# Two expert layers on eight cores: the two weight layouts of the up projections taken in another order

**Trace summary.** The page is one execution under the profiler, slowest core; times in us unless marked ns, Lnnn a source line. Parts: engine busy times, 40 slices in busy tenths (PEclk is TensorE's granted clock), DMA queues, the critical chain, the costliest instruction groups (busy, mean ns, idle before and its releaser), DMA issues.

```text
span 247.4 us, 4630 instructions; the slowest of 8 cores (243.4 to 247.4 us)
## 1 busy us (share of the span) xinstructions
PE 231.7 (94%) x1851; PEld 179.7 (73%) x1867; DVE 121.1 (49%) x339; ACT 99.5 (40%) x195; POOL 57.4 (23%) x76
## 2 busy tenths in 40 slices
PE   7998899799989999999999998889999899899994
PEld 3786657388868799999595756785967557669993
DVE  2858758612782531312416349796153343454632
ACT  3633245173086520102425357785244222572112
POOL 5998912600000400069000006270000010000000
PEclk9999999999759999999999999999999999999998
DMA  6999999995000595599896094000000000000000
GB/s 135 262 255 232 241 380 310 340 323 213 3 0 3 133 249 131 137 269 268 222 267 185 1 265 164 3 0 0 3 0 3 0 3 0 3 0 3 0 3 13
DMA packets 9766, 31.03 MB, mean 125 GB/s; under 512 B 1792, under 2 KB 3116, under 8 KB 9520
## 3 DMA queue, kind: packets, MB, share of 16 engines
q1 hardware_dynamic: 9600, 30.14, 43.5%
q10 hardware_dynamic: 144, 0.59, 0.7%
HBM read 30.64 MB, written 0.08 MB: 124 GB/s over the span
## 4 chain that ended last, share of the span: by engine, by line
PE 75%; DVE 13%; ACT 3%; DMA 3%; issue 2%; SPq 1%; DVEq 0%; ACTq 0%
PE ps L1099 9%; PE ps L1119 9%; PE ps L183 7%; PE ps L1104 6%; PE ps L759 5%; PE ps L1328 5%; PE ps L1348 4%; DMA early<-in_pl_w 3%; PE ps L784 3%; PE ps L559 2%; PE ps L1317 2%; PE ps L795 2%; DVE early L402 2%; PE ps L1318 2%; PE ps L1285 1%
## 5 line engine op out<-in xcount | busy, mean ns | idle before, releaser
L183 PE MATMUL ps<-idle 128*128 128x512 bf16 x175 | 46.8, 395 | 2.5 <-POOL idle L1638 1.3
L183 PEld LDWEIGHTS ps<-idle 128*128 128x128 bf16 x191 | 19.3, 103 | 18.4 <-issue 3.2
L178 ACT ACT_TABLE_LOAD x21 | 26.9, 1283 | 1.1 <-PEq L1854 0.7
L1132 ACT ACTIVATE early<-ps 128x408 f32<-128x408 f32 (+2 forms) x18 | 7.6, 423 | 41.7 <-PE ps L1104 41.6
L1191 DVE TENSOR_TENSOR ht<-early,ps 128x408 f32<-128x408 f32 (+2 forms) x18 | 8.5, 471 | 30.9 <-ACT early L1132 30.1
L1099 PE MATMUL ps<-xm,big_w 128*128 128x102 f32 (+1 forms) x192 | 22.5, 267 | 0.0
L1099 PEld LDWEIGHTS ps<-xm,big_w 128*128 128x128 f32 (+1 forms) x192 | 22.0, 182 | 0.1
L1119 PE MATMUL ps<-big_w,ht 128*128 128x192 f32 (+1 forms) x96 | 19.7, 343 | 0.0
L1408 POOL CAST soft_w_high<-big_w 97x1536 fp32r<-97x1536 f32 x4 | 5.8, 1462 | 59.3 <-PE ps L1306 37.7
L1119 PEld LDWEIGHTS ps<-big_w,ht 128*128 128x128 f32 (+1 forms) x96 | 15.2, 189 | 1.8 <-DVE ht L1191 0.3
L384 POOL TENSOR_SCALAR early<-ident,vec 96x96 f32<-96x96 f32 x27 | 14.3, 549 | 2.1 <-DMA ident<-in_ident 2.1
(11 more groups left out here) (252 smaller groups left out, 412.8 us busy)
## 6 DMA issues: line engine op xcount, KB each, us to landing
big_w<-in_m_up SPq DMA_DIRECT2D x8, 768.0 KB, 20.4
big_w<-in_soft_w SPq DMA_DIRECT2D x8, 576.0 KB
big_w<-in_m_down SPq DMA_DIRECT2D x8, 384.0 KB, 21.2
big_w<-in_m_up SPq DMA_DIRECT2D x8, 288.0 KB, 5.9
attn_w<-in_a_k SPq DMA_DIRECT2D x2, 576.0 KB, 12.1
big_w<-in_m_down SPq DMA_DIRECT2D x8, 144.0 KB, 7.2
attn_w<-in_m_shared_up SPq DMA_DIRECT2D x1, 1152.0 KB, 8.1
rows<-in_rows SPq DMA_DIRECT2D x1, 872.5 KB
```

The costliest lines, as they stand in the source:

```text
L178: act.activation(warm[:, c:c + 1], eps[:, :], fn)
L183: pe.matmul(ps[:, bank, :], idle[:, 0:128], idle, start=True, stop=True)
```

**Old kernel.**

| what | value |
|---|---|
| median of 3 runs | 248.31 us (247.91 to 250.64) |
| the profiled execution's own time | 249.21 us |
| its span on the slowest core | 247.4 us |
| spans of the 8 cores | 243.4 to 247.4 us |
| TensorE busy (PE) | 231.7 us, 94% |
| TensorE weight loads (PEld) | 179.7 us, 73% |
| VectorE / ScalarE busy | 121.1 us / 99.5 us |
| share of the chain that ended last: full parts L1099, halves L1104, down L1119 | 9%, 6%, 9% |
| window 84.4 to 118.6 us (layer 1): PE busy | 34.20 of 34.20 us |

**Computes.**

```python
# layer 1: 8 experts, hidden width 512, the best expert only
for e in range(8):
    oe = silu(xe @ w1[e]) * (xe @ w2[e]) @ w3[e]          # w1, w2: 192 x 512, w3: 512 x 192
    out = out + where(mask_e, oe, 0.0)
# layer 3: 8 experts, hidden width 192, top 2, and a shared expert of hidden width 768
g = silu(einsum('bsd,edh->bseh', x, w_gate))
u = einsum('bsd,edh->bseh', x, w_up)
routed = einsum('bse,bsed->bsd', dense_g, einsum('bseh,ehd->bsed', g * u, w_down))
shared = silu(x @ ws_gate) * (x @ ws_up) @ ws_down
return alpha * shared + (1.0 - alpha) * routed
```

**Modification.** Experts are taken in pairs. The even one issues its full part, then its halves; the odd one its halves, then its full part. The down projection of the last expert of the pair in front stands between the full part and the halves of the even one, and that of the even one stands behind the pair. The flags that start and stop an accumulation and the signals that a projection is complete move with the part that now comes first or last.

```diff
--- before.py
+++ after.py
@@ -1093,24 +1093,38 @@
                 pe.wait_ge(c.loaded[e], c.arrived[e])
                 if e >= 2:
                     pe.wait_ge(c.sems["hid_ev"], e - 1)
-                x = tok(xm[:, 0, :])[:, :, 0:T]
+                if e % 2 == 0:
+                    hidden_full(e, True)
+                    if e >= 2:
+                        down_pe(e - 1)
+                    hidden_halves(e, False)
+                else:
+                    hidden_halves(e, True)
+                    hidden_full(e, False)
+
+            def hidden_full(e, first):
+                rows_, nc_, up, _, _ = c.experts[e]
                 for w in range(2):
                     for m4 in range(nc_):
-                        pe.matmul(ps[0:rows_, 2 * (e % 2) + w, NT * m4:NT * m4 + NT],
-                                  up[:, w, rows_ * m4:rows_ * m4 + rows_], x, start=m4 == 0, stop=False)
+                        m = pe.matmul(ps[0:rows_, 2 * (e % 2) + w, NT * m4:NT * m4 + NT],
+                                      up[:, w, rows_ * m4:rows_ * m4 + rows_], tok(xm[:, 0, :])[:, :, 0:T],
+                                      start=first and m4 == 0, stop=not first and m4 == nc_ - 1)
+                    if not first:
+                        m.then_inc(c.sems["hid_mm"], 1)
+
+            def hidden_halves(e, first):
+                rows_, nc_, up, _, _ = c.experts[e]
                 for m4 in range(nc_):
                     for w in range(2):
                         at = slice(64 * w, 64 * w + 64)
                         m = pe.matmul(ps[0:rows_, 2 * (e % 2) + w, NT * m4:NT * m4 + NT],
                                       up[at, 2, rows_ * m4:rows_ * m4 + rows_], tok(xm[at, 1, :])[:, :, 0:T],
-                                      start=False, stop=m4 == nc_ - 1)
-                        if m4 == nc_ - 1:
+                                      start=first and m4 == 0, stop=not first and m4 == nc_ - 1)
+                        if not first and m4 == nc_ - 1:
                             m.then_inc(c.sems["hid_mm"], 1)
 
-            hidden(0)
-            for e, (rows_, nc_, _, down, _) in enumerate(c.experts):
-                if e + 1 < len(c.experts):
-                    hidden(e + 1)
+            def down_pe(e):
+                rows_, nc_, _, down, _ = c.experts[e]
                 pe.wait_ge(c.sems["hid_ev"], e + 1)
                 if e >= 2:
                     pe.wait_ge(c.sems["acc_ev"], e - 1)
@@ -1118,6 +1132,13 @@
                 for m4 in range(nc_):
                     m = pe.matmul(ps[:, 4 + e % 2, 0:D], x[:, m4, :], down[:, m4, :], start=m4 == 0, stop=m4 == nc_ - 1)
                 m.then_inc(c.sems["down_mm"], 1)
+
+            last = len(c.experts) - 1
+            for e in range(0, last, 2):
+                hidden(e)
+                hidden(e + 1)
+                down_pe(e)
+            down_pe(last)
 
         def moe_act(act, c):
             act.wait_ge(c.sems["r_arg"], 1)
```

**Predicted.** TensorE's own stream was taken to bound both expert layers. Savings of 1.1 us in layer 1, 1.0 in layer 3 and 0.1 at the end sum to 2.2; with a little lost, 246.3 us, range 244.9 to 248.3.

**After the run.** Run time went down by 0.58%.

| | before | after |
|---|---|---|
| median of 22 runs each | 249.36 us | 248.21 us |
| lowest | 247.91 us | 246.75 us |
| ratio, disturbed runs left out | | 0.9942, 95% interval 0.9922 to 0.9963 |
| span of the profiled execution | 247.4 us | 246.4 us |

Runs in which the cores of one die were slowed by a lower granted clock, or that were over 1.5% above the fastest of their kernel, are the disturbed ones. The change makes the kernel 0.58% faster, 1.4 us of 249.4, with an interval of 0.9 to 1.9 us. From the page of the kernel after: the busy shares, and two of the three groups of lines of the expert layers, which are now L1109 (full parts), L1120 (halves) and L1133 (down projection).

The account below looks back on a forecast made before the run.

Parts of the forecast that it names:

- no change beyond 1%: Whole kernel: the measured time stays within 1% of the time before, chance 0.60.
- TensorE bounds both layers, and the gain is the switches between full array and halves that are no longer made: Both expert layers: TensorE's matmuls run without a gap, so only fewer full-array to half-array switches save time, 2.1 us together.
- The price of a way in and out: Each expert pair saves one entry and exit of the halves: 1.1 us over layer 1, 1.0 us over layer 3.
- the 0.19 that the prediction worked out from runs of 12 and 16: Layer 1: fixed price in us of each run of halves, paid for draining into the next full-array matmul.
- the rest, estimated at 0.08 us: Layer 1: cost of entering the halves, estimated at 0.05 to 0.1 us and added to the 0.19 us a pair.
- The new places don't add waits: Both layers: enough work still separates a down projection from its hidden values, about 1.3 us even in layer 3.
- 0.1 us at the very end: Last expert: its first projection completes half a full part before its second, so silu hides there, saving 0.1 us.
- The fear that the granted clock falls in the denser expert layers: Expert layers: a clock dip costs 3 us, giving 249.3 us; slower by over 1% had chance 0.07.

**Why the prediction had the mechanism right and missed a wait.**

What was forecast: 2.0 us less than 248.31 (246.3, from a sum of 2.2), range 244.9 to 248.3, most likely within 1%. What was measured over 22 runs each: a ratio of 0.9942, 1.4 us less. The time after, 248.21 us, is at the very top of the range, beside a kernel before that came to 249.36 us in the same runs. The greatest chance was given to no change beyond 1%; the change is smaller than that, but real. Two steps behind the sum were wrong, in opposite directions, and nearly cancel: the stretches from layer 1's experts to the store became 1.75 us shorter, close to the 2.0 forecast, and that closeness is luck. The main cause of the measured outcome: joining the half-array runs of two experts takes switches out of TensorE's stream, which with a shorter end of layer 3 is worth 3.3 us in all, and one new wait for VectorE in layer 3, with what hangs on it, takes 1.5 us of that back.

**TensorE bounds both layers, and the gain is the switches between full array and halves that are no longer made: right.** Layer 1 became 1.37 us shorter, from 37.71 to 36.34 us. With the down projection moved between the full part and the halves but the halves of two experts kept apart, an expert took 4.36 us against 4.33 before: no gain. Only joining the halves gives it.

**The price of a way in and out, taken as 0.27 us a pair in layer 1 and 0.2 us in layer 3: too small.** Layer 1 shows 8.66 - 8.33 = 0.33 us a pair. In layer 3, with the wait below removed, a routed pair takes 228.69 - 224.90 = 3.79 us against 235.92 - 231.77 = 4.15 before, so 0.36 us. Only the first pair of each layer, which has no down projection in it, gains less (0.29 and 0.27 us up to its first down projection). The shorter halves of layer 3 don't make the switch cheaper: joining two runs of 16, 12 and 8 half-array matmuls saves 0.18, 0.17 and 0.17 us, near the 0.19 that the prediction worked out from runs of 12 and 16. What was sized too small is the rest, estimated at 0.08 us and measured at 0.15 to 0.19: a full part that doesn't lead into halves is shorter by 0.09 us in layer 1 and a down projection that doesn't follow halves by 0.08 (1.33 against 1.41). The first weights behind a switch aren't loaded ahead, and that is the likely reason, not one that a run here tested. By the Trainium skill, "TensorE: Matmul & The Clock Gate", Step-by-step: what each phase is for, the engine pulls weight loads ahead of matmuls in flight when the row groups don't conflict or when they go to the background buffer; the trace agrees between full-array runs (0.09 to 0.16 us ahead) and shows no such load ahead at a switch.

**"The new places don't add waits": wrong, and this is what made the kernel gain less than forecast.** The prediction counted TensorE's own time between an expert's last up-projection matmul and its down projection, about 1.3 us in layer 3, and took it as enough for silu and product. It didn't ask whether VectorE is free then. It isn't, once: behind the first routed expert's product (expert 2) stand twelve small instructions for the second-best expert and the gates, from 228.12 to 230.5 us, and an addition to the output, and VectorE works in the order of its program. Expert 3's product came at 230.88 us instead of about 228.7 (an estimate: with the queue out of the way it came 1.05 us after the start of the full part, here 227.66), and TensorE stood still for 1.31 us, on all eight cores. In the old order the same product, just as late, had 0.56 us to spare. The cause of the wait is shown by moving that VectorE work one expert earlier: the wait is gone, layer 3 from its router to the store takes 23.01 us instead of 24.55, and the kernel 0.9845 of the time before (0.979 to 0.990). The same move under the old order changed nothing (0.9993, 0.9958 to 1.0028). By the Trainium skill, "TensorE: Matmul & The Clock Gate", Architectural detail: the array is 16× 32×32, not 1× 128×128, VectorE is a strict first-in, first-out queue; the trace agrees, since a product whose inputs were ready stood there for over 2 us.

**0.1 us at the very end: right in kind, and larger.** The two last down projections of layer 3 take 1.61 us together instead of 1.86, so 0.25 less. Before, a weight load there waited 0.32 us for the last product; now the last silu starts before the last full part has ended, and of that wait 0.15 us or nothing is left, depending on the core.

**The fear that the granted clock falls in the denser expert layers: not borne out.** In the page of the kernel after, the clock reads nine tenths or more in every slice of the expert layers, and its dips (0.8, 0.5, 0.8) lie ahead of them, at 62 to 80 us. On all eight cores of that trace it is 1.00 from 80 to 122 us and from 214 to 238 us.

The balance, from layer 1's first expert matmul to the store: switches and the shorter end give 3.29 us (1.37 in layer 1 and 1.93 in layer 3, rounded, 0.25 of it the end); the one wait, with the 0.08 us that its place costs, takes 1.54; 1.75 are left. The forecast had 2.2 with no wait in it.

**What to carry to other kernels.**

A matmul stream that changes between full-array and row-tiled work pays for each way in and out, here 0.33 us for both together with runs of 16 matmuls and 0.36 with runs of 8: put row-tiled runs side by side. When an order on one engine is tightened, look up every producer's whole queue at the new point of need, and not only its own duration: here one product made TensorE start 1.47 us late and took back almost half of a gain of 3.29. A step done once in a loop (here the gates) is the first place to look, because averages over the loop hide it.

**What the runs showed of the hardware that wasn't expected.**

The granted clock falls in some executions and cores ahead of the expert layers, and this scatters the time by more than the change is worth. The table by stage of two cores of the kernel before, first the slowest one:

```profile
core 6: us, PE busy (x) PEld busy (x) DVE busy (x) ACT busy (x) POOL busy (x), PEclk, DMA share, GB/s
60.00:65.00 5.00, 4.94 (x83) 4.26 (x82) 2.30 (x5) 0.00 (x0) 0.00 (x0) 0.98 0.06 23
65.00:70.00 5.00, 4.58 (x13) 3.01 (x12) 4.49 (x11) 1.75 (x5) 0.00 (x0) 0.50 0.00 0
70.00:75.00 5.00, 4.52 (x48) 4.12 (x48) 4.32 (x9) 4.26 (x7) 0.00 (x0) 0.50 0.00 0
```

and a core whose clock did not fall:

```profile
60.00:65.00 5.00, 4.94 (x82) 4.24 (x83) 2.51 (x5) 0.00 (x0) 0.00 (x0) 1.00 0.01 3
65.00:70.00 5.00, 3.42 (x22) 2.67 (x23) 4.93 (x12) 3.46 (x7) 0.00 (x0) 1.00 0.00 0
```

Both had 4.94 us of matmuls in the 5 us in front, of the same stream, and were 0.2 us apart in it. One fell to 0.50, which is the level of 1.2 GHz, and the other stayed at 2.4. The first reached layer 1's experts at 84.20 us and the second at 80.90, 3.3 us earlier, more than twice the measured effect of the change. Why one core falls and another doesn't stays open.

A second disturbance is rarer. At the end of layer 1 VectorE converts its sum to bf16, in 0.26 us. In the run with the changed order and the gates one expert earlier it took 1.85 us on the slowest core (core 5), beside a long instruction of GpSimd:

```profile
115.93 3.43 POOL L1431 TENSOR_TENSOR soft_w_low<-big_w,soft_w_high 97x1536 fp32r<-97x1536 f32 x1
...
117.63 1.85 DVE L1245 CAST early<-early 128x192 bf16<-128x192 f32 x1
```

The conversion ended at 119.48 us, 0.12 after the GpSimd instruction, and layer 1 took 37.93 us there instead of 36.34. On core 7 of the same execution it took 0.88 us and also ended just behind that instruction. On the 46 other cores of the six traces the GpSimd instruction was over before the conversion began, and the conversion took 0.26 us. Waiting for GpSimd is what these rows suggest; no run moved either instruction to test it. On core 5 the clock then fell too (0.54 and 0.61 from 122 to 126 us), and the stretch between the layers took 99.10 us instead of 97.68.
